# One queue in order of need for the first loads, and a tile's first statistics beside the root of the tile before

### What is the reference?

```python
def layernorm(x): return (x - mean(x)) / sqrt(var(x) + 1e-5)      # over the last axis

# x: 4 x 2048 x 2048, float32; 16 heads of 128; hidden size 8192
def attn(x):
    q, k, v = x @ w_q.T, x @ w_k.T, x @ w_v.T                      # split into 16 heads
    o = softmax(q k^T / sqrt(128)) v                               # per head
    return o @ w_o.T
def ffn(x):
    return (silu(x @ w_gate.T) * (x @ w_up.T)) @ w_down.T

x = x + layernorm(attn(layernorm(x)))
x = x + layernorm(ffn(layernorm(x)))
```

### What was edited?

The loads of input tiles move from SyncE's queue to GpSimd's, which also carries the identity and the weights. The order there is now tile 0, identity, tile 1, chunk 0, tile 2, chunk 1, tile 3, chunk 2, tile 4, chunk 3, and then tiles 5 to 15, each behind its wait for a free buffer; the chunks no longer wait for input tiles. The second weight group and the first query and key weights follow after tile 15. On VectorE tiles are no longer measured one ahead: each tile's statistics and normalization stand together, but from tile 6 to 14 the first of the four statistics instructions of the next tile is put between the aggregation and the reciprocal. On TensorE the parts of tiles 0 to 3 are dealt out anew between the transpositions, and from tile 4 on the transposition of the next tile stands ahead of the tile's last quarter and not ahead of its whole product.

```diff
@@ -181,7 +181,6 @@
 
     dI = C("dI")
     vK = C("vK")
-    k_ident = dma("g", IDENT.r(0, 128), idn[:, :], dI)
     op("v", lambda e: e.memset(ONES.r(0, 128), 1.0))
     op("v", lambda e: e.memset(KON.r(0, 1), EPS))
     k_const = op("v", lambda e: e.memset(KON.r(1, 1), -SH), vK)
@@ -210,8 +209,8 @@
 
     def x_load(tc):
         if tc >= 5:
-            wt("y", xnorm[tc - 5])
-        x_in[tc] = dma("y", XS[tc % 5].r(0, 2048), xb[tc * 128:(tc + 1) * 128, :], dX[tc % 5])
+            wt("g", xnorm[tc - 5])
+        x_in[tc] = dma("g", XS[tc % 5].r(0, 2048), xb[tc * 128:(tc + 1) * 128, :], dX[tc % 5])
 
     def row_aggr(p):
         wt("v", (vB, vB.n))
@@ -225,15 +224,19 @@
         wt("v", rs)
         return rs
 
-    def x_stats(tc):
+    def x_stats(tc, blocks):
         p, xs = tc % 2, XS[tc % 5]
         wt("v", x_in[tc], aggr.get(tc - 2))
-        for c in range(4):
+        for c in blocks:
             op("v", lambda e, c=c: e.bn_stats(ST.r(p * 24 + c * 6, 6), xs.r(c * 512, 512)), vB)
+
+    def x_norm(tc):
+
+        p, xs = tc % 2, XS[tc % 5]
+        x_stats(tc, range(1 if tc >= 7 else 0, 4))
         aggr[tc] = row_aggr(p)
-
-    def x_norm(tc):
-        p, xs = tc % 2, XS[tc % 5]
+        if 6 <= tc < NTC - 1:
+            x_stats(tc + 1, range(1))
         row_rstd(p, aggr[tc])
         if tc >= 2:
             wt("v", xt_pe[tc - 2])
@@ -259,12 +262,10 @@
 
     wv_in = {}
 
-    def wv_load(g, after=(None, None, None, None)):
-
-        for c in range(4):
+    def wv_load(g, chunks=range(4)):
+        for c in chunks:
             if g >= 2:
                 wt("g", v_pe[(NTC - 1, g - 2)])
-            wt("g", after[c])
             wv_in[(g, c)] = dma("g", WV.r((g % 2) * 8192 + c * 2048, 2048), wv[g, c, :, :], dWV[g % 2][c])
 
     v_pe = {}
@@ -303,49 +304,52 @@
         src = wq if m % 2 == 0 else wk
         w_in[m] = dma("g", W.r((m % 3) * 2048, 2048), src[m // 2, :, :], dW[m % 3])
 
-    def x_norm_behind(tc):
-
+
+    x_load(0)
+    k_ident = dma("g", IDENT.r(0, 128), idn[:, :], dI)
+    for c in range(4):
+        x_load(c + 1)
+        wv_load(0, [c])
+
+    def x_next(tc):
         if tc < NTC:
-            x_stats(tc)
-        x_norm(tc - 1)
-        if tc + 4 < NTC:
-            x_load(tc + 4)
-
-    for tc in range(5):
-        x_load(tc)
-    wv_load(0, [x_in[tc] for tc in range(4)])
-
-    def x_at_once(tc):
-        x_stats(tc)
-        x_norm(tc)
-        x_load(tc + 5)
-
-
-    for tc in range(4):
-        x_at_once(tc)
+            x_norm(tc)
+            if tc + 5 < NTC:
+                x_load(tc + 5)
+
+
+    x_next(0)
+    x_transpose(0)
+    x_next(1)
+    v_part(0, 0, 0)
+    x_transpose(1)
+    x_next(2)
+    v_part(1, 0, 0)
+    for tc in (2, 3):
+        for t in range(tc - 1):
+            v_part(t, 0, tc - 1)
         x_transpose(tc)
-        if tc:
-            for t in range(tc):
-                v_part(t, 0, tc - 1)
-            for c in range(tc):
-                v_part(tc, 0, c)
-    x_at_once(4)
+        x_next(tc + 1)
+        v_part(tc - 1, 0, tc - 1)
+        for c in range(tc):
+            v_part(tc, 0, c)
+    for t in range(2):
+        v_part(t, 0, 3)
+        v_out(t, 0)
     x_transpose(4)
-    x_at_once(5)
-    for t in range(4):
+    x_next(5)
+    for t in range(2, 4):
         v_part(t, 0, 3)
         v_out(t, 0)
     for k in range(4, NTC):
-        if k == 4:
-            x_at_once(6)
-            x_stats(7)
-        elif k + 3 <= NTC:
-            x_norm_behind(k + 3)
+        for c in range(3):
+            v_part(k, 0, c)
         if k + 1 < NTC:
             x_transpose(k + 1)
-        v_proj(k, 0)
-    wv_load(1, [x_in[tc] for tc in (7, 9, 11, 13)])
-    wt("g", x_in[NTC - 1])
+            x_next(k + 2)
+        v_part(k, 0, 3)
+        v_out(k, 0)
+    wv_load(1)
     for m in range(3):
         w_load(m)
     for g in (1, 2, 3):
```

More of the change, by code:

```diff
@@ L226, in row_rstd @@
         return rs
-    def x_stats(tc):
+    def x_stats(tc, blocks):
         p, xs = tc % 2, XS[tc % 5]
         wt("v", x_in[tc], aggr.get(tc - 2))
-        for c in range(4):
+        for c in blocks:
             op("v", lambda e, c=c: e.bn_stats(ST.r(p * 24 + c * 6, 6), xs.r(c * 512, 512)), vB)
-        aggr[tc] = row_aggr(p)
     def x_norm(tc):
         p, xs = tc % 2, XS[tc % 5]
+        x_stats(tc, range(1 if tc >= 7 else 0, 4))
+        aggr[tc] = row_aggr(p)
+        if 6 <= tc < NTC - 1:
+            x_stats(tc + 1, range(1))
         row_rstd(p, aggr[tc])
```

### What did one profiled run look like?

The page is one execution under the profiler, slowest core; times in us unless marked ns, Lnnn a source line. Parts: engine busy times, 40 slices in busy tenths (PEclk is TensorE's granted clock), DMA queues, the critical chain, the costliest instruction groups (busy, mean ns, idle before and its releaser), DMA issues.

```text
span 2278.8 us, 26636 instructions; the slowest of 8 cores (2276.7 to 2278.8 us)
## 1 busy us (share of the span) xinstructions
PE 2240.6 (98%) x10528; PEld 1018.2 (45%) x10528; DVE 573.4 (25%) x771; ACT 567.8 (25%) x743; POOL 132.9 (6%) x252
## 2 busy tenths in 40 slices
PE   5999999999999999999999999999999999999998
PEld 3544444444444444444444444444444444444443
DVE  6400045454554557601000001010000000000005
ACT  4411266666666651200000000000000000000003
POOL 0000000000000000000000000000000010000000
PEclk9999999999999999999999999999999999999999
DMA  9720021411414157654444444444444374445447
GB/s 265 162 44 2 10 35 22 75 28 32 71 23 71 28 111 187 164 93 74 75 80 77 74 75 80 78 74 75 79 78 74 65 145 68 83 66 86 72 83 258
DMA packets 61689, 190.49 MB, mean 84 GB/s; under 512 B 21632, under 2 KB 21632, under 8 KB 56448
## 3 DMA queue, kind: packets, MB, share of 16 engines
q0 software_dynamic: 36864, 134.27, 35.8%
q1 hardware_dynamic: 8064, 50.34, 6.3%
q10 hardware_dynamic: 16640, 4.20, 1.0%
HBM read 302.06 MB, written 16.78 MB: 140 GB/s over the span
## 4 chain that ended last, share of the span: by engine, by line
PE 96%; DMA 1%; issue 1%; ACT 1%; DVE 1%; DVEq 0%; SPq 0%; ACTq 0%; POOLq 0%
PE ps L167 96%; DMA wvs<-wv 1%; DMA xs<-xb 1%; ACT kt L173 0%; DVE st L232 0%; ACT pt L170 0%; ACT pvc L173 0%; DVE xn L240 0%; ACT x L170 0%; ACT sdv L170 0%; ACT ln1t L173 0%; SPq L164 0%; DVE x L831 0%; DVE fs L814 0%; DVEq L849 0%
## 5 line engine op out<-in xcount | busy, mean ns | idle before, releaser
L167 PE MATMUL ps<-ln3t,we 128*128 128x512 bf16 x3872 | 835.9, 379 | 0.0
L167 PEld LDWEIGHTS ps<-ln3t,we 128*128 128x128 bf16 x3872 | 378.9, 98 | 456.8
L167 PE MATMUL ps<-ln1t,w 128*128 128x512 bf16 x1536 | 371.7, 379 | 3.3 <-ACT kt L173 3.3
L170 ACT ACTIVATE pt<-ps,kon 128x1024 bf16<-128x1024 f32 x256 | 285.1, 1115 | 190.4 <-PE ps L167 190.4
L170 ACT ACTIVATE sil<-ps 128x512 f32<-128x512 f32 x128 | 76.3, 597 | 780.0 <-PE ps L167 779.6
L167 PEld LDWEIGHTS ps<-ln1t,w 128*128 128x128 bf16 x1536 | 148.1, 98 | 190.1 <-issue 15.5
L167 PE MATMUL ps<-wvs,ln1t 128*128 128x512 bf16 x1024 | 225.3, 381 | 6.3 <-DMA wvs<-wv 6.3
L167 PE MATMUL ps<-ring,ga 128*128 128x512 bf16 x1024 | 222.1, 379 | 0.4
L167 PE MATMUL ps<-ring,gb 128*128 128x512 bf16 x1024 | 221.7, 379 | 0.0
L167 PEld LDWEIGHTS ps<-wvs,ln1t 128*128 128x128 bf16 x1024 | 100.0, 98 | 125.6 <-issue 9.3
L167 PEld LDWEIGHTS ps<-ring,ga 128*128 128x128 bf16 x1024 | 100.0, 98 | 121.9 <-issue 1.8
(11 more groups left out here) (59 smaller groups left out, 895.2 us busy)
## 6 DMA issues: line engine op xcount, KB each, us to landing
ring<-wd POOLq DMA_DIRECT2D x64, 512.0 KB, 6.0
we<-wu POOLq DMA_DIRECT2D x61, 512.0 KB, 5.9
we<-wg POOLq DMA_DIRECT2D x60, 512.0 KB, 6.0
xs<-xb SPq DMA_DIRECT2D x16, 1024.0 KB, 14.8
wvs<-wv POOLq DMA_DIRECT2D x16, 512.0 KB, 11.9
w<-wq POOLq DMA_DIRECT2D x16, 512.0 KB, 6.1
w<-wk POOLq DMA_DIRECT2D x16, 512.0 KB, 6.0
xr<-xb SPq DMA_DIRECT2D x8, 1024.0 KB, 7.1
```

The source lines that it names most:

```text
L167: return op("t", lambda e: e.matmul(dst, lhsT, rhs, start=start, stop=stop), ctr)
L170: return op("s", lambda e: e.activation(dst, src, fn, bias=bias, scale=scale), ctr)
```

### How long did it take before?

| what | before |
|---|---|
| time, median of 3 runs | 2283.08 us (2280.57 to 2641.86) |
| time of the profiled execution | 2280.66 us |
| its span on the slowest core | 2278.8 us (cores 2276.7 to 2278.8) |
| TensorE busy, whole span | 2240.6 us, 98% |
| VectorE, ScalarE busy, whole span | 573.4 us, 567.8 us (25% each) |
| granted TensorE clock, mean | 0.998 to 0.999 of full speed |
| 20 to 30 us: TensorE, VectorE busy; DMA share | 6.66, 6.14 us; 1.01 |
| 50 to 60 us: TensorE, VectorE busy; DMA share | 7.50, 9.37 us; 1.00 |
| 80 to 100 us: TensorE, VectorE busy; DMA share | 20.00, 6.83 us; 0.51 |

### What did the forecast say?

TensorE was taken to set the time over the whole span; with VectorE pacing the tiles, its first stage would end at 91 to 96 us instead of 99.3, saving 3 to 8 us, 6 likeliest: 2277 us, range 2268 to 2284.

### What happened to the run time?

Run time stayed within half a per cent, up by 0.19%.

The changed kernel is slower: median 2287.23 us of 13 runs (2286.62 to 2632.67) against 2283.08 us for the kernel before (13 runs, 2280.57 to 2746.88). The ratio is 1.0019, with a 95% interval of 1.001 to 1.0028, or some 4 us. Medians and ranges here are of all runs, ratios leave out the runs that were disturbed by a lower granted clock on some cores; the highest figures are such runs.

The account below looks back on a forecast made before the run.

Parts of the forecast that it names:

- moves the time by less than 2%: Whole kernel: time within 2% of the kernel before, chance 0.97; faster by over 2% 0.01, slower by over 2% 0.02.
- The step that failed: VectorE, first 100 us: ten tiles from the sixth on need 43.5 us, so the last is normalized at 85 to 89 us.
- the root that the forecast had called hidden: VectorE, first 100 us: five tiles took 21.74 us, 4.35 each, with the wait for the root already hidden.
- the forecast 35 to 39: Single load queue: the sixth tile lands at 35 to 39 us; before, its statistics began at 35.99.
- 6.4 had been worked out: Load queues, first 110 us: 3.1 us for each tile and 3.3 us for each chunk.
- 6 to 7 were forecast: TensorE after the last tile's normalization: a transposition and about one tile and a quarter left, some 6 to 7 us.
- the 12 us of waiting that the forecast called in reach: TensorE, first 100 us: of 24.9 us idle for tiles and chunks, about 12 us can be won.
- The rival: Single queue carries tiles slower than two did, VectorE starts its run of ten 8 us later: 2287 us; over 2% slower: 0.02.

### Why was the prediction wrong?

The forecast was 2277 us, 2268 to 2284, from 3 to 8 us saved; measured were 2287.23 us, 4 us lost. That the change moves the time by less than 2% was right.

**Main cause.** The change put the transposition of the next tile ahead of the last quarter of a tile's product, where a whole product had followed it. ScalarE's four copies keep the next product waiting until 2.81 us after the transposition starts; the transposition and one quarter cover only 1.9 us of it, and TensorE stands idle for 0.88 us in each of eleven tiles, 9.7 of the 13.8 us that it waits for copies in this stage. A tile takes 5.39 us instead of 4.35; beside the 0.88 us, four matmuls ahead of a wait take 1.03 us where they take 0.86 within a product. This move alone, made in the kernel before, gives 5.39 us a tile and a ratio of 1.0028 (1.0017 to 1.0039); with the last half behind the transposition instead of the last quarter it is 4.53 us and 0.9995.

**The step that failed** was that ten more tiles from the sixth on need 43.5 us, since VectorE had taken 4.35 us a tile with the root already hidden. They took 53.48 us (normalizations at 42.71 and 96.19). VectorE's own work hardly grew (statistics 40.3 us for all tiles, 39.5 before), but it now waited up to 1.55 us a tile for the root that the forecast had called hidden, mostly 0.95. The rate was taken from a stage whose order the change rewrites, and the forecast looked at VectorE and at the queues, and not at what stands behind the transposition on TensorE or ahead of the root on ScalarE. The diff shows both. Nor was 4.35 VectorE's pace alone: in the kernel before, TensorE's own work on a tile took 0.90 and 3.45 us, without a wait from 61 to 91 us.

**A second loop lay below.** The change also issues a tile's root on ScalarE behind the copies of the tile before. In the changed kernel a tile's variance was ready at 51.16 us (aggregation at 50.90, 0.26 us), and its root ran at 52.30, after the copies. With the whole product put back and nothing else, a tile took 4.77 us (2285.12 us in all), in a chain of transposition, copies, root, normalization and next transposition; with the root issued ahead of the copies as well it took 4.35. The Trainium skill, page "PSUM — Partial Sum Buffer", section "Engine vs sequencer instructions", says that "ScalarE/VectorE/GpSimdE queues are strict FIFO"; this trace agrees, since the root started only 1.14 us after its operand was ready, behind the copies. So statistics beside the root were not at fault (4.35 us a tile with them), and the 4.35 of the forecast could be had, in another order of issue. That kernel took 2280.01 us, with seven of eight runs under all eleven of the kernel before, and its first group ended some 2 us earlier; its ratio, 1.0005 (0.9973 to 1.0036), includes one run of 2304.37 us and shows no gain.

**What was right.** The sixth tile's statistics began at 39.04 us, at the end of the forecast 35 to 39: tile and chunk follow each other every 6.3 us (statistics at 20.37, 26.68 and 32.96 us), where 6.4 had been worked out. From the last transposition (98.41 us) TensorE had 6.3 us to go, where 6 to 7 were forecast: it began the last tile's product at 101.22, and 16 matmuls take about 3.45. That was in part luck: a transposition and a tile and a quarter of work are 5.2 us, and the rest is the wait for copies that the forecast did not have. And 9.2 of the 12 us of waiting that the forecast called in reach were won back: waits for tiles and chunks fell from 24.9 to 15.7 us, though 4.1 us of that came back at once as waits for copies among the first tiles (13.8 less 9.7). The new order of tiles 0 to 3 on TensorE, where those 4.1 us lie, was run by no kernel alone; what it gains or costs by itself is not shown.

**The sum as it was.** From the transposition of tile 5 to the end of the first product, eleven times 1.04 us (5.39 less 4.35) were lost, 11.4 us. Against it, at that transposition the changed kernel was 0.83 us later (44.50 against 43.67) with three more quarters of product done (2.58 us), a gain of 1.75; and a wait of 2.50 us in the kernel before, with 1.71 us of slowed work behind it, was gone, a gain of 4.2. What is left, 5.4 us, is what the issue of the third group's weight chunks shows, which waits for the end of the first group's product: 105.37 instead of 99.98 us.

**The rival came true in the number and not in the cause.** "Slower, 2287 us" had been given for a single queue that moves tiles more slowly, so that VectorE starts its ten tiles 8 us late. VectorE's normalization of tile 5 stood at 42.71 us in the changed kernel and at 41.31 in the kernel before, 1.4 us later; and the new queue alone, in the kernel before, took 2284.12 us, ratio 1.0003 (0.9992 to 1.0014), with the first group done some 2 us later. The queue can thus be a small part of the loss and not its main cause. The Trainium skill, page "DMA: Bandwidth & Descriptors", section "Issuing engines are not separate DMA queues", has it that transfers started by several engines share the same DMA engines and that starting them from several saves only issue time; this run agrees as far as its interval goes.

### What carries over to other kernels?

When a change moves an operation within an engine's order, read for each engine what stands directly behind and ahead of it, and add up the loop: here 2.81 us pass on TensorE from a transposition's start until its copies are done, the transposition fills 0.89 of them, and a quarter product some 0.9 to 1.0. A rate read from a trace (4.35 us a tile) holds only as long as the order that gave it; and under a loop that is opened there may be another, as the trace of the run with the whole product put back showed here (4.77 us).

### What did the runs show of the hardware that was not expected?

One longer wait of TensorE could bring the clock down and so cost more than its length; many short ones did not bring it down. In the kernel before, timeline of TensorE:

```profile
55.03 1.39 PE L167 MATMUL ps<-ident,xn 128*128 128x128 bf16 x16 [2.50 <-DVE xn L240]
56.21 5.00 PE L167 MATMUL ps<-wvs,ln1t 128*128 128x512 bf16 x16
```

Transposition and product took 1.71 us longer than the 1.06 and 3.62 us of the next tiles. By stretches of the same kernel (us, busy us of each engine, granted clock, DMA share, GB/s):

```profile
52.50:55.00 2.50, 0.03 (x1) 0.00 (x1) 2.22 (x5) 0.96 (x3) 0.00 (x0) 1.00 0.98 275
55.00:57.50 2.50, 2.47 (x20) 1.68 (x21) 2.28 (x6) 1.99 (x4) 0.00 (x0) 0.62 1.07 300
57.50:61.00 3.50, 3.50 (x14) 1.48 (x13) 3.43 (x5) 0.07 (x1) 0.00 (x0) 0.79 1.05 248
```

and the changed kernel:

```profile
40.00:105.00 65.00, 54.99 (x378) 28.58 (x377) 44.81 (x76) 32.81 (x73) 7.60 (x13) 1.00 0.77 201
```

After 2.50 us of idle TensorE the granted clock was 0.62 for the next stretch, between the two levels of 1.2 and 2.4 GHz on average. In the changed kernel, with TensorE busy 54.99 of 65 us and its idle time spread over waits of some 0.88 us after tile 4, it stayed at 1.00, and the transpositions stayed at 1.06 us. That a wait of such length brings the clock down is no fixed rule: in the changed kernel with the whole product put back and nothing else the clock was 1.00 after 2.62 us of idle time (42.2 to 44.8 us), in the kernel before with the new queue alone it was 0.58 after 2.53 us (57.1 to 60 us), and in the changed kernel with the whole product behind the transposition and the root ahead of the copies 0.62 after 2.43 us (43.4 to 46 us). What tells these apart stays open. Nor does the column show every slow stretch: the first transposition of the kernel before, at 13.03 us, took 1.86 us instead of 1.06 while the clock of 10 to 20 us is given as 1.00.
